# Second-layer transposes moved from TensorE to VectorE blocks and a round trip through DRAM

### Which function is being tuned?

```python
h = take(W.T, x)                                    # 16 x 512 x 256
n = layernorm(h)
u = gelu(n @ W_u.T + b_u) * sigmoid(n @ W_g.T + b_g)
# per step t:  s = s @ A.T + (u @ Bm.T)[t];  y[t] = s @ Cm.T + D
h = h + y
n = layernorm(h)
h = h + (silu(n @ wg.T) * (n @ wu.T)) @ wd.T        # hidden 768, weights int * 1/127
```

### What was edited?

For tiles 1 to 15 of the second phase `xn` is transposed on VectorE in 32x32 blocks into `xb`, in two instructions. Four DMAs write `xb` to the DRAM tensor `x_dram` (pieces of 1 KB), one DMA reads it back as `xw` (4 KB per partition), so that the blocks stand where a whole transpose would put them. ScalarE and VectorE split from `xw` in SBUF where they split from `xt_ps` in PSUM. The transposes of these tiles leave TensorE. `norm_apply` of tile j+1 moves from behind `hid_mul(j, 2)` to ahead of `hid_mul(j, 1)` (for j = 0 to behind `hid_lo(0, 0)`), followed by the block transposes; the statistics of the odd rows move ahead of the sum of the even rows. On the queue of SyncE the blocks are stored and loaded ahead of the output store of the tile before and of the next state input. `down(j, 0)` waits for each half of `out_set` where it needs it instead of for both. The groups of `xn` stand in another order.

```diff
+        xb = raw[:, 0:2].rearrange("p n k d -> p (n k d)").rearrange("p (b k c) -> p b k c", k=KD, c=P)
+        xw = raw[:, 2:4].rearrange("p n k d -> p (n k d)").rearrange("p (a k c) -> p a k c", k=KD, c=P)
+        x_dram = nc.dram_tensor("x_dram", (BLOCKS, SQ, BLOCKS, KD * P), F32, kind="Internal").ap()
...
+        def x_rows(n, k):
+            if on_pe(n):
+                return xt_ps[:, k, :].rearrange("p (r a i) -> p r a i", a=BLOCKS, i=SQ)
+            return xw[:, :, k, :].rearrange("p a (r i) -> p r a i", i=SQ)
...
+            def store_blocks(n):
+                sp.wait_ge(xb_set, moved_to(n))
+                if moved_to(n) > 1:
+                    sp.wait_ge(xw_loaded, 16 * (moved_to(n) - 1))
+                for a in range(BLOCKS):
+                    sp.dma_start(x_dram[:, :, a, :].rearrange("b j x -> j b x"),
+                                 xb[a * SQ:(a + 1) * SQ].rearrange("p b k c -> p b (k c)")).then_inc(xb_stored, 16)
+            def load_whole(n):
+                sp.wait_ge(xb_stored, 16 * BLOCKS * moved_to(n))
+                if not on_pe(n - 1):
+                    sp.wait_ge(xlo_set, 2 * n)
+                sp.dma_start(xw.rearrange("p a k c -> p (a k c)"),
+                             x_dram.rearrange("b j a x -> (b j) (a x)")).then_inc(xw_loaded, 16)
...
-            for j in range(LAST):
+            for j in range(TILES):
+                if j < LAST:
+                    store_blocks(TILES + j + 1)
+                    load_whole(TILES + j + 1)
+                if j > 0:
+                    store(j - 1)
                 if j + BV_AHEAD < TILES:
                     load_next(j + BV_AHEAD)
-                store(j)
...
                 def down(j, m):
                     pe.wait_ge(hlo_set, KH * j + m + 1)
-                    if m == 0:
-                        if j > 0:
-                            pe.wait_ge(out_set, 2 * j)
-                        else:
-                            pe.wait_ge(yt_added, 4)
+                    if m == 0 and j == 0:
+                        pe.wait_ge(yt_added, 4)
                     for r in range(GROUPS):
+                        if m == 0 and j > 0 and r % 2 == 0:
+                            pe.wait_ge(out_set, 2 * j - 1 + r // 2)
...
                     gate_up(j, 4)
-                    if j < LAST:
-                        if j + 2 < TILES:
-                            pe.wait_ge(p_set, j + 3)
-                        else:
-                            pe.wait_ge(yt_added, 2 * j + 4)
-                        transposes(TILES + j + 1)
                     gate_up(j, 5)
...
             def x_hi(n):
                 for k in range(KD):
-                    act.wait_ge(xt_done, 2 * n + k + 1)
-                    act.activation(x_of(n)[:, HI, k, :], xt_ps[:, k, :], ACT.Copy).then_inc(xhi_set, 1)
+                    if on_pe(n):
+                        act.wait_ge(xt_done, 2 * n + k + 1)
+                    else:
+                        act.wait_ge(xw_loaded, 16 * moved_to(n))
+                    act.activation(x_part(n, HI, k), x_rows(n, k), ACT.Copy).then_inc(xhi_set, 1)
...
+            def to_blocks(n):
+                dve.wait_ge(xn_set, n + 1)
+                if moved_to(n) > 1:
+                    dve.wait_ge(xb_stored, 16 * BLOCKS * (moved_to(n) - 1))
+                for k in range(KD):
+                    last = dve.transpose(xb[:, :, k, :].rearrange("p b (r i) -> p r b i", i=SQ),
+                                         xn[:, :, k * P:(k + 1) * P].rearrange("p r (b j) -> p r b j", j=SQ))
+                last.then_inc(xb_set, 1)
...
                     true_add(j + 1, ODD, xt_ps[:, :, 0:DIM])
+                    true_stats(j + 1, ODD)
                     true_add(j + 2, EVEN, xt_ps[:, :, DIM:])
-                    true_stats(j + 1, ODD)
                     true_stats(j + 2, EVEN)
...
+                if 0 < j < LAST:
+                    norm_apply(TILES + j + 1)
+                    to_blocks(TILES + j + 1)
                 for m in range(1, KH - 1):
                     hid_mul(j, m)
                     hid_lo(j, m - 1)
+                    if m == 1 and j == 0:
+                        norm_apply(TILES + 1)
+                        to_blocks(TILES + 1)
                     if m == 1 and j > 0:
                         add_down(j - 1)
-                    if m == 2 and j < LAST:
-                        if j + 2 < TILES:
-                            true_sum(j + 2, xt_ps[:, 0, :])
-                        norm_apply(TILES + j + 1)
+                    if m == 2 and j + 2 < TILES:
+                        true_sum(j + 2, xt_ps[:, 0, :])
```

More of the change, by code:

```diff
@@ L47 @@
 FIRST_PIECE = 3
+SQ = 32
+BLOCKS = P // SQ
 SHARED_TILES = 9
@@ L128, in build @@
         warm_set = sem("warm_set")
+        xb_set = sem("xb_set")
+        xb_stored = sem("xb_stored")
+        xw_loaded = sem("xw_loaded")
         bv_stored = [sem("bv_stored0"), sem("bv_stored1")]
@@ L212, in x_of, with on_pe, moved_to, x_part @@
             return xT_early if n in (1, 3) else xT
+        def on_pe(n):
+            return n <= TILES
+        def moved_to(n):
+            return n - TILES
+        def x_rows(n, k):
+            if on_pe(n):
+                return xt_ps[:, k, :].rearrange("p (r a i) -> p r a i", a=BLOCKS, i=SQ)
+            return xw[:, :, k, :].rearrange("p a (r i) -> p r a i", i=SQ)
+        def x_part(n, part, k):
+            return x_of(n)[:, part, k, :].rearrange("p (r a i) -> p r a i", a=BLOCKS, i=SQ)
         def state(i):
@@ L348, in transposes @@
                             c = s * STATES + g * P
-                            t = pe.transpose(xt_ps[:, k, c:c + P], xn[:, 2 * g + s, k * P:(k + 1) * P], ident[:, :])
+                            t = pe.transpose(xt_ps[:, k, c:c + P], xn[:, 2 * s + g, k * P:(k + 1) * P], ident[:, :])
                     t.then_inc(xt_done, 1)
@@ L852, in norm_apply @@
                 if n > 0:
-                    dve.wait_ge(xt_done, 2 * n)
+                    if on_pe(n - 1):
+                        dve.wait_ge(xt_done, 2 * n)
+                    else:
+                        dve.wait_ge(xb_set, moved_to(n - 1))
                 for r in range(GROUPS):
-                    last = dve.tensor_scalar(xn[:, r, :], hres[:, (n % TILES) * GROUPS + r, :],
+                    g, s = divmod(r, 2)
+                    last = dve.tensor_scalar(xn[:, 2 * s + g, :], hres[:, (n % TILES) * GROUPS + r, :],
                                              mv[:, slot, r, 0:1], rstd[:, slot, r:r + 1], ALU.subtract, ALU.mult)
                 last.then_inc(xn_set, 1)
+            def to_blocks(n):
[6 more added lines that the diff above has]
+                last.then_inc(xb_set, 1)
             def x_lo(n):
@@ L861, in x_lo @@
                     dve.wait_ge(xhi_set, 2 * n + k + 1)
-                    dve.tensor_tensor(x_of(n)[:, LO, k, :], xt_ps[:, k, :], x_of(n)[:, HI, k, :].bitcast(F32),
+                    dve.tensor_tensor(x_part(n, LO, k), x_rows(n, k), x_part(n, HI, k).bitcast(F32),
                                       ALU.subtract).then_inc(xlo_set, 1)
```

### What does the profiler show before the change?

The page is one execution under the profiler, slowest core; times in us unless marked ns, Lnnn a source line. Parts: engine busy times, 40 slices in busy tenths (PEclk is TensorE's granted clock), DMA queues, the critical chain, the costliest instruction groups (busy, mean ns, idle before and its releaser), DMA issues.

```text
span 583.3 us, 9197 instructions
## 1 busy us (share of the span) xinstructions
PE 576.9 (99%) x3510; PEld 513.4 (88%) x3510; DVE 406.1 (70%) x863; ACT 245.8 (42%) x432; POOL 159.7 (27%) x200
## 2 busy tenths in 40 slices
PE   9999999999999999999999999999999999999997
PEld 7888899998999999888888888888888888888986
DVE  3877677777677525877667667668668768768755
ACT  4655465544544441243343343343343343343433
POOL 6788877757752600100000000000000000000000
PEclk9999999999999999999999999999999999999999
DMA  6262212222110020001011011011010010001002
GB/s 191 82 226 83 81 55 63 71 66 73 56 55 19 20 64 27 19 20 38 18 55 37 19 55 37 19 55 38 19 54 37 24 50 37 28 27 38 36 2 75
DMA packets 16286, 30.16 MB, mean 52 GB/s; under 512 B 2800, under 2 KB 5488, under 8 KB 16240
## 3 DMA queue, kind: packets, MB, share of 16 engines
q1 hardware_dynamic: 11808, 20.35, 10.0%
q0 software_dynamic: 3072, 8.39, 5.0%
q10 hardware_dynamic: 1360, 0.79, 0.5%
HBM read 16.94 MB, written 12.58 MB: 51 GB/s over the span
## 4 chain that ended last, share of the span: by engine, by line
PE 95%; DVE 2%; ACT 1%; issue 0%; POOL 0%; DVEq 0%; ACTq 0%; POOLq 0%
PE up_ps L557 30%; PE st_ps L585 15%; PE up_ps L395 14%; PE st_ps L413 8%; PE xt_ps L537 6%; PE xt_ps L349 5%; PE xt_ps L424 3%; PE st_ps L358 3%; PE st_ps L424 3%; PE st_ps L366 2%; PE up_ps L502 1%; PE up_ps L366 1%; PE xt_ps L358 1%; PE up_ps L443 1%; DVE xn L855 0%
## 5 line engine op out<-in xcount | busy, mean ns | idle before, releaser
L557 PE MATMUL up_ps<-xT,w_ff 128*128 128x512 f32 x768 | 193.3, 394 | 0.0
L557 PEld LDWEIGHTS up_ps<-xT,w_ff 128*128 128x128 f32 x768 | 137.7, 188 | 25.2
L790 ACT ACTIVATE work<-up_ps 128x512 f32<-128x512 f32 x96 | 57.6, 600 | 175.1 <-PE up_ps L557 175.1
L1022 DVE TENSOR_TENSOR work<-up_ps,work 128x512 f32<-128x512 f32 x96 | 66.3, 690 | 61.5 <-ACT work L790 60.1
L289 POOL TENSOR_SCALAR var_eps<-mv 128x4 f32<-128x4 f32 x32 | 7.4, 233 | 348.5 <-DVE mv L831 348.4
L585 PEld LDWEIGHTS st_ps<-w_ff,hT 128*128 128x128 f32 x752 | 97.7, 188 | 5.3
L585 PE MATMUL st_ps<-w_ff,hT 128*128 128x256 f32 x752 | 99.0, 281 | 0.0
L395 PE MATMUL up_ps<-xT,w 128*128 128x512 f32 x336 | 84.2, 399 | 0.0
L395 PEld LDWEIGHTS up_ps<-xT,w 128*128 128x128 f32 x336 | 61.3, 188 | 12.8
L281 POOL DMA_INDIRECT hres<-table,idx x64 | 66.1, 1033 | 19.4 <-issue 17.4
L1015 DVE TENSOR_TENSOR hT<-work,hT 128x512 fp32r<-128x512 f32 x96 | 65.7, 684 | 2.1 <-ACT hT L797 0.6
(11 more groups left out here) (98 smaller groups left out, 628.2 us busy)
## 6 DMA issues: line engine op xcount, KB each, us to landing
out<-hres SPq DMA_DIRECT2D x15, 512.0 KB, 2.8
bv_dram<-bv SPq DMA_DIRECT2D x16, 256.0 KB, 2.0
s_in<-bv_dram SPq DMA_DIRECT2D x16, 256.0 KB, 2.6
hres<-table,idx POOLq DMA_INDIRECT x64, 2.8
hres<-w_gate SPq DMA_DIRECT2D x1, 768.0 KB, 4.5
hres<-w_up SPq DMA_DIRECT2D x1, 768.0 KB, 7.0
hres<-w_down SPq DMA_DIRECT2D x1, 768.0 KB, 8.8
out<-hres SPq DMA_DIRECT2D x2, 256.0 KB, 2.2
```

The lines of the kernel that those rows point to most:

```text
L557: mm = pe.matmul(up_ps[:, 2 * (m % 2) + side, :], w_gu[:, ws, k, c:c + P], xT[:, rs, k, :], start=n == 0, stop=n == KD * len(parts) - 1)
L790: act.activation(silu[:, m % 2, :], up_ps[:, 2 * (m % 2), :], ACT.Silu, scale=SCALE).then_inc(silu_set, 1)
L1022: dve.tensor_tensor(hid[:, m % 2, :], up_ps[:, 2 * (m % 2) + 1, :], silu[:, m % 2, :], ALU.mult).then_inc(hid_set, 1)
```

### What were the times without the change?

| | before |
|---|---|
| median of 3 runs | 586.24 us (585.79 to 586.39) |
| profiled execution | 585.62 us, span 583.3 us |
| TensorE matmul busy | 576.9 us, 99% |
| VectorE busy | 406.1 us, 70% |
| ScalarE busy | 245.8 us, 42% |
| GpSimd busy | 159.7 us, 27% |
| chain that ended last | TensorE 95%, VectorE 2%, ScalarE 1% |
| granted TensorE clock | 1.0 of full speed |

### What happened to the run time?

The edit saved 1.5% of the run time.

The kernel takes 576.62 us (median of 4 runs, 576.16 to 578.36) against 586.32 us before (585.79 to 586.57). The ratio is 0.9847 with a 95% interval of 0.9835 to 0.9859, so 9.7 us are won.

A forecast was written before the change was run, and what follows sets the result against it. TensorE, busy 99% of the span, was taken to bound the kernel. From 586.2 us, minus 11.9 for transposes, plus 2 for VectorE waits and 1.5 for the round trip, came 577.8; predicted 578 us, range 573.5 to 592.

The forecast's parts named there:

- The transposes' price: Eight transposes leaving TensorE in 15 of 16 second-layer tiles: 0.79 us each tile, 11.9 us at most won.
- The expected wait for VectorE in every tile: Gating product of block 1, delayed by normalization and block transposes: 0.1 to 0.2 us per tile, about 2 us in 14.
- The round trip's wait: DRAM write and read back take about 7.3 us, fitting by about 1 us; only tile 0's later blocks cost 1.5 us.
- The way to slower: VectorE transpose takes 1.2 us or more; each tile waits some 1.3 us, kernel about 592 us; chance of slower 0.23.

### Why was the prediction right?

The forecast was 578 us, 8 us less than before; the kernel took 576.62, 9.7 less. The main cause is the one named: TensorE sets the end, and the transposes of 15 tiles left it. An inner tile fell from 21.79 to 20.92 us, so 15 tiles give 15 x 0.87 = 13.1 us. With the new order alone and all transposes still on TensorE the kernel took 586.00 us and a tile 21.79 us, which shows that the new order does not bring the gain.

That the sum came within 1.2 us is partly luck, since its misses offset each other: the transposes were worth 1.2 us more than forecast and a wait of 2 us did not come, while the head of tile 1 cost 0.7 us more and tile 14 cost 1.45 us that were not in the sum.

**The transposes' price was a little low.** The forecast took the distance from the start of the transposes to the start of the next matmul, 0.79 us a tile. Removing them gave 0.87. The rest lies behind them. Timeline of TensorE with only tile 1's transposes kept, then its next tile without them:

```profile
253.44 1.04 PE L394 MATMUL xt_ps<-ident,xn 128*128 128x128 f32 x8
254.24 2.09 PE L602 MATMUL up_ps<-xT,w_ff 128*128 128x512 f32 x8
256.17 3.00 PE L630 MATMUL st_ps<-w_ff,hT 128*128 128x256 f32 x24
...
273.39 3.84 PE L602 MATMUL up_ps<-xT,w_ff 128*128 128x512 f32 x16
277.08 3.00 PE L630 MATMUL st_ps<-w_ff,hT 128*128 128x256 f32 x24
```

The block behind the transposes takes 256.17 - 254.24 = 1.93 us from start to start; in the next tile two such blocks take 277.08 - 273.39 = 3.69, or 1.85 each. The 0.08 us is lost where TensorE turns from transposes back to the long matmuls. One transpose lasts 272 ns (median) in the trace before, but eight of them occupy only 0.80 us. The Trainium skill, TensorE: Matmul & The Clock Gate, Part 4, gives about 275 ns for one in the context of one kernel; the trace agrees for the duration, and here that figure is no price, since the transposes overlap.

**The expected wait for VectorE in every tile did not come.** The forecast was 0.1 to 0.2 us in each of 14 tiles, 2 us. It had the gating product end at 401.0 in the tile whose matmuls start at 400.98. In the kernel after it ends 0.13 us before TensorE's block starts (398.80 and 398.93), and no wait is noted. Nor is one hidden: the block starts 1.43 us behind the group of matmuls ahead of it, with the block transposes and without them. The transposes were priced well (1.3 us; 1.31 measured). But the forecast had product and need within 0.02 us of each other and booked 0.1 to 0.2 us of wait for it, which its own working did not give. The margin was thin all the same: 1.18 us more of VectorE work there made each tile 1.19 us longer. From the start of the normalization (395.50) to the end of the product (398.80) it took 3.30 us, where adding full durations had given 3.4. Operations on VectorE start a little before the one ahead has ended: the two transposes start 1.22 us before the product (396.92 and 398.14) and last 1.31.

**One such wait came where none was forecast.** In tile 14 the sum of even rows is missing, which in the other tiles fills VectorE's wait for GpSimd. VectorE stood idle 1.48 us for rstd, the factor of each row that GpSimd computes, and TensorE 1.19 us for the product. The tile took 19.62 us; before it was 19.04, or 18.17 less the 0.87 of its transposes, so its price is 1.45 us. With the new order and the transposes still on TensorE VectorE stood idle the same 1.48 us, and the tile was only 0.15 us longer than before. So 0.15 comes with the order and 1.3 with the block transposes behind it. That VectorE would be in time with the sum put back is not shown; no run has tried it.

**The round trip's wait was named but short.** The forecast took 1.5 us once, at the head of the tile after the first; TensorE waited 2.03 us. The way through DRAM took 8.0 us there where 7.3 had been reckoned. The stores were quicker than reckoned, 3.7 us from the first issue to the issue of the read (250.43 and 254.09) instead of 4.5, and the 512 KB read took 4.2 us instead of 2.8, the time of an output store. A 256 KB load of the next state input was issued beside the read at 255.81; whether that or the read itself makes it longer is open, since no run has it alone. With the blocks read straight from where VectorE wrote them (the round trip left out, and with it the step that puts them in their places) the kernel took 574.20 us, 2.4 us less, and inner tiles kept their 20.9 us. With that one tile's transposes given back to TensorE it took 574.78 us, faster than the change as made, though one more tile of transposes (0.87 us) was paid. In the inner tiles the blocks are ready earlier relative to the need. There the read takes 4.0 us and ScalarE waits 1.05 us for it, but VectorE is done with the next tile's input 0.34 us before TensorE begins on it (387.00 and 387.34), and TensorE does not wait. The forecast had put this margin at 1 us.

The sum with measured terms: 586.3 - 13.1 + 2.2 (head of tile 1, 12.94 us behind the group of twelve matmuls in tile 0 instead of 10.75) + 1.45 (tile 14) = 576.9 us, against 576.62 measured.

**The way to slower was real but its condition did not hold.** It said that transposes of twice the length would make each tile wait about 1.3 us and the kernel take about 592 us. With every block transpose done twice the kernel took 595.78 us, and an inner tile 22.11 us, 1.19 more. That is more than 592; longer waits at the head of tile 1 (2.25 us) and in tile 14 (2.38 us), which the forecast had not counted, are in it too. The change wins because a 32x32-block transpose of 128x512 costs VectorE 0.65 us and not 1.3. With each block transpose done a second time the 9.7 us of gain become 9.8 us of loss (595.78 against 585.98), or 8.5 in the one execution whose mean clock was 1.0 (594.46).

### What carries over to other kernels?

When one engine is busy 99% of the span, work taken from it is worth the distance between the starts of its neighbours, with and without it, and not its busy time. Before giving that work to another engine, look in one repetition for the product that the bound engine wants next: its slack there, and not the busy share (70% here), says how much fits. Then look at the first and the last repetition that do this work by themselves, because both waits that were left (2.0 and 1.2 us) lay there, where the schedule differs from the steady one.

### What did the runs show of the hardware?

In the profiled execution TensorE's clock fell after its 2.03 us wait for the round trip. Busy time of TensorE in stretches of the kernel after (window, its length, busy us and instructions, granted clock, DMA share, GB/s):

```profile
258.00:260.00 2.00, 0.08 (x1) 1.00 0.06 23
260.00:263.00 3.00, 3.00 (x9) 0.67 0.01 3
263.00:266.00 3.00, 3.00 (x11) 0.76 0.00 0
266.00:270.00 4.00, 4.00 (x27) 1.00 0.00 0
```

The clock was 2.4 GHz (granted 1.00) through the idle stretch. It shows 0.67 and 0.76 of that as means of the two stretches behind it, a mix of the levels 1.2 and 2.4 GHz, and 1.00 again from 266 on. The eight matmuls at 259.92 took 2.94 us instead of 2.02, and the tile 22.68 instead of 20.92, so the drop cost 1.8 us. In the other three executions the mean clock was 1.0 and the times were 1.5 to 2.2 us lower, so the change does not bring this drop in every execution. With each block transpose done twice the clock fell behind both long waits of the profiled execution: behind 2.25 us of idling it was 0.63 from 262 to 266 us, behind 2.38 us it was 0.85 from 562 to 573. In the kernels whose longest wait in this phase was 1.2 us the traces show no drop. What decides it was not tried.

A 512 KB output store landed later behind a 512 KB read: 2.8 us from issue to landing before, and 2.8 with the round trip left out, against 4.9 for the same store issued 0.4 us behind the read. Whether the store slowed the read (4.0 us) is not shown, since the read never ran alone.
